# A four-layer graph network on one core: neighbour lists made a whole graph earlier, and first-attention scores moved from VectorE to ScalarE and TensorE

## The chip, the cores and the metric

The kernel runs on one core of a Trainium2 chip. The core has TensorE (PE: matmuls; PEld is its weight load), VectorE (DVE), ScalarE (ACT), GpSimd (POOL, which here issues the indirect gathers) and SyncE (SP, which here issues the plain loads and stores). The metric is the device time of one launch in microseconds (us). Durations and waits are read from one profiled execution.

## The reference

Eight graphs of N = 1024 nodes with C = 128 channels go through four layers, each applied as `x = x + layer(relu(layernorm(x)), adj)`. What matters here:

```
# layer 0: of the first 25 neighbours (by index) of each node, the maximum of their rows; then a linear layer
scores = where(adj != 0, -arange(N), -inf);  idx = top_k(scores, 25)
agg = max over the listed rows of h (0 joins in where degree <= 25);  out = relu([h, agg] @ W + b)
# layer 1: attention, softmax over axis 1 (the rows i)
e = leaky_relu(s1[i] + s2[j], 0.2);  att = softmax(where(adj > 0, e, -9e15), axis=1);  out = elu(att @ hW)
# layer 2: attention, softmax over the last axis;  layer 3: two graph convolutions with elu
```

Layer 0 needs a list per graph (which 25 rows each node gathers), made from the adjacency alone. The lists therefore can be made at any time before the gather. Layer 1 takes its softmax down the columns, so the kernel holds its scores transposed, with `leaky_relu` and the mask transposed as well.

## The kernel before

Each engine runs its own program, written out by hand, and the engines wait for one another through counting semaphores. A graph is held as eight tiles of 128 nodes. There is one `iteration(g, q)` per graph `g` on each engine (q is g's parity, which picks one of two buffers): graphs 0 to 3 in a loop of two trips with two graphs each, 4 to 7 written out. Within an engine everything goes in the order in which it is written.

- **Lists.** DVE makes them: `select_pass` (12 passes for each adjacency tile, L692 to L733), `spread` and `pick` (L745 to L775), `classes`, `place`, `mark` (which builds `onehot` in the memory of `maskT`), two short TensorE steps (`rank`, `sort_lists`), and `list_nodes` (L807), which writes `order[q]`. In `iteration(g)` these steps stand for graph g + 2, spread between the layers of graph g, and the first tiles of graph g + 3 at its end.
- **Gathers.** POOL's `gather(g + 1)` runs beside iteration g: 122 indirect DMAs (`gather_slot`, L395) and eight scatters (`scatter_best`, L403). It waits for `lists_ready` and for the stored rows (`h0_stored`). DVE's `reduce(g + 1, t)` (L816) takes the maximum of each tile's rows as soon as they land, and a scatter waits for its reduce.
- **Rows that are gathered.** `normalise0(g + 2)` (ACT, L519) makes them from x; its moments come from DVE's third `norm` of iteration g (`coming`), and SP's `store_h0` puts them in memory.
- **Layer 0.** TensorE transposes the graph's rows into psB, ACT copies them (`hT`, L564), then TensorE transposes the whole mask (`transpose_mask`, 64 blocks, L1153) and ACT copies that (`move_maskT`, L505). After this come bias and x-half of the linear layer (L1196, L1199), the transposed aggregate (L1094) and its half (L1207). DVE adds the result to x (L937).
- **Layer 1.** `project` makes row scores in psC, column scores in psD and the projected nodes in psA; ACT copies the last to `gn` (L479). For each tile, DVE's `leaky` (L831) writes psA from psC, DVE's `masked` (L845) adds `maskT` and takes the row minimum, ACT takes the exponential (`softmax`, L489), DVE inverts the sum (L882), ACT scales `gn` (`scale_rows`, L499), TensorE adds into psB (L1218). psA is one buffer, so the next `leaky` follows `masked`. Three select passes stand in each tile's turn.
- Layers 2 and 3 are touched only by which graph's list steps stand in them, and by where `normalise0` stands.

Of the kernel before, what the change touches and what calls it, by code (L numbers as in the profile page):

```python
# [5 lines left out]
ALU = mybir.AluOpType  # L6
# [8 lines left out]
P = 128  # L15
# [19 lines left out]
def gnn_stack(nc, x, adj, L0_gnn_W, L0_gnn_b, L1_gnn_W, L1_gnn_a, L2_gnn_W, L2_gnn_a,  # L35
# [15 lines left out]
    with ExitStack() as ctx:  # L51
# [26 lines left out]
        score_w = sb("score_w", [P, 4, P], F32)  # L78
# [23 lines left out]
        order = [sb(f"order{q}", [P, T, KINDS], U32) for q in range(2)]  # L102
        atleast = sb("atleast", [P, T, KINDS + 1], BF16)
# [10 lines left out]
        maskT = sb("maskT", [P, T, N], BF16)  # L114


        onehot = maskT[:, :, :].bitcast(F16)
# [35 lines left out]
        psDb = psD[:, :].bitcast(BF16).rearrange("p (h t i) -> p h t i", h=2, t=T)  # L153
# [11 lines left out]
        dve_turn = sem("dve_turn")  # L165
        pe_turn = sem("pe_turn")
# [29 lines left out]
        maskT_ps = sem("maskT_ps")  # L196
        maskT_sb = sem("maskT_sb")
# [47 lines left out]
        def _(sp):  # L245
# [70 lines left out]
            for t in range(2, T):  # L316
                load_adj(1, t)
            for t in range(5):
                load_adj(2, t)
# [3 lines left out]
            def iteration(g, q, left=3):  # L323
                o = 1 - q
                if left >= 1:
                    for t in range(3):
                        load_kinds(g + 1, t)
                if left >= 2:
                    load_adj(g + 2, 5)
                    load_adj(g + 2, 6)  # L330
                    sp.wait_ge(h0T_ps, g + 1)
                    sp.sem_inc(sp_turn, 1)
                    load_x0(g + 2, q)
                    load_adj(g + 2, 7)
                if left >= 3:
                    for t in range(3):
                        load_adj(g + 3, t)
# [7 lines left out]
                if left >= 3:  # L345
                    load_adj(g + 3, 3)
                    load_adj(g + 3, 4)
# [119 lines left out]
        def _(act):  # L467
            def projections(g, layer):
# [4 lines left out]
                act.wait_ge(rows_ps, 2 * g + 1 + layer)  # L473

                nc.scalar.mul(rowneg02[:, :], psC[:, :], SLOPE)
                act.wait_ge(columns_ps, 2 * g + 1 + layer)
                nc.scalar.mul(colneg[:, :], psD[:, 0:T], SLOPE - 1.0).then_inc(scores_sb, 1)
# [23 lines left out]
            def move_maskT(g):  # L501

                for t in range(T):
                    act.wait_ge(maskT_ps, 8 * g + t + 1)
                    nc.scalar.copy(maskT[:, :, t * P:(t + 1) * P], psDb[:, t % 2]).then_inc(maskT_sb, 1)  # L505
# [56 lines left out]
            def iteration(g, q, left=3):  # L562
# [7 lines left out]
                if left == 0:  # L570
                    move_maskT(g)
                if left >= 1:
                    normalise_x(g, q, 1)
                projections(g, 0)
                for t in range(T):
# [24 lines left out]
                if left >= 2:  # L600
                    normalise0(g + 2, q)
# [21 lines left out]
            score_w_v = score_w[:, :, :].rearrange("p (l a) c -> p l a c", l=2)  # L623
            nc.scalar.mul(score_w_v[:, :, 0, :], turned[:, :, 0, :], -1.0)
# [13 lines left out]
        def _(dve):  # L638
# [166 lines left out]
            def list_nodes(g, q):  # L805
                dve.wait_ge(lists_ps, g + 1)
                V.tensor_scalar(order[q][:, :, :], sorted_keys, -1.0, float(N), ALU.mult, ALU.add).then_inc(lists_ready, 1)  # L807
# [15 lines left out]
            def leaky(g, layer, t):  # L823

                if layer == 0:

                    if t == 0:
                        dve.wait_ge(proj_sb, 2 * g + 1)
                    else:
                        dve.wait_ge(score_ready, 16 * g + t)  # L830
                    return step(V.scalar_tensor_tensor(out=psA[:, :], in0=psC[:, :], scalar=colneg[:, t:t + 1],  # L831
                                                       in1=rowneg02[:, :], op0=ALU.add, op1=ALU.min))
                if t >= 2:
                    dve.wait_ge(score_ready, 16 * g + 8 * layer + t - 1)
# [3 lines left out]
            def masked(g, layer, t, made):  # L838
# [5 lines left out]
                dve.wait_ge(dve_step, made)  # L844
                V.tensor_tensor_reduce(out=score[:, t % 2, :], in0=((tmp, hcT)[t % 2] if layer else psA)[:, :], in1=(maskT, mask)[layer][:, t, :],  # L845
                                       scale=1.0, scalar=3e38, op0=ALU.add, op1=ALU.min,
                                       accum_out=negmax[:, t:t + 1]).then_inc(score_ready, 1)

            def attention(g, q, layer, ahead):

                if layer == 0:
                    along = [(5 + i % 2, i // 2) for i in range(2 * PASSES)]
                else:
                    along = [(7, i) for i in range(PASSES)]
                made = leaky(g, layer, 0)
                for t in range(T):
                    if layer == 0:
                        if ahead:  # L860
                            for tile, n in along[3 * t:3 * t + 3]:
                                select_pass(g + 2, q, tile, n)
                        masked(g, layer, t, made)
                        if 1 <= t < T - 1:
                            invert_sum(g, t - 1)
                        made = leaky(g, layer, t + 1) if t + 1 < T else None
                    else:
                        after = leaky(g, layer, t + 1) if t + 1 < T else None
                        masked(g, layer, t, made)
                        made = after  # L870
                        if ahead:
                            for tile, n in along[3 * t:3 * t + 3]:
                                select_pass(g + 2, q, tile, n)
                            if t == 4:
                                spread(q, 1)
                            if t >= 5:
                                pick(q, 1, ((0, 1), (2, 3), (4, 5, 6))[t - 5])
# [47 lines left out]
            def iteration(g, q, left=3):  # L925
# [5 lines left out]
                V.tensor_scalar(flat(mask[:, :, :]), flat(kinds[:, :, :]), 0.0, BIG, ALU.is_le, ALU.mult).then_inc(mask_ready, 1)  # L931
# [357 lines left out]
```

## Time and profile before

| | us |
|---|---|
| median of 3 runs | 1772.61 (1769.63 to 1774.36) |
| the profiled execution, its own time | 1772.13 |
| its span, first to last instruction | 1770.0 |
| busy: DVE | 1325.9 (75%) |
| busy: POOL | 1077.8 (61%) |
| busy: PE | 955.1 (54%) |
| busy: ACT | 677.0 (38%) |

No engine is busy throughout. The first 255 us prepare lists for graphs 0 and 1 and gather graph 0; then eight iterations follow, each begun by DVE's first mask (L931). Busy shares are averages over stages with different limits, so the argument goes stage by stage, by what each engine waited for. The mean granted TensorE clock is 0.834 of full speed, where 0.5 is 1.2 GHz and 1.0 is 2.4 GHz.

### The profile page before, as it was taken

What the parts mean: (1) busy time and instruction counts of PE and PEld (TensorE: products, weight loads), DVE (VectorE), ACT (ScalarE), POOL (GpSimd) and SP (SyncE); (2) the same over time, 40 slices, a digit from 0 to 9 for tenths busy, and PEclk for the clock granted to TensorE, in tenths of its full rate; (3) what the DMA queues carried; (4) which work ended last, traced back from release to release, by engine and by line L of the source; (5) the groups of instructions that cost most, each with busy time, mean ns of one, the idle gap of its engine ahead of it and who ended that gap; (6) DMA issues with size and microseconds to landing.
All of it is one profiled execution on the core that took longest, in us unless ns stands there. A gap on an engine that the chain in (4) does not pass through costs nothing.

```text
span 1770.0 us, 19879 instructions
## 1 busy us (share of the span) xinstructions
PE 955.1 (54%) x5846; PEld 637.7 (36%) x5862; DVE 1325.9 (75%) x3574; ACT 677.0 (38%) x1118; POOL 1077.8 (61%) x1056
## 2 busy tenths in 40 slices
PE   0000013357754775477645774378546864877477
PEld 0000013155422643264414542264326441734163
DVE  6894635799689986999689968998789548744662
ACT  2100012245433553345433553346334543544343
POOL 0177777775677747774777667775777577740000
PEclk9999996878876886788886887789778888888789
DMA  6143324222632255224532263215421432130000
GB/s 217 61 134 74 96 82 127 51 62 81 212 76 62 48 183 135 54 58 127 167 77 62 66 226 76 62 48 176 131 53 46 121 109 51 50 100 16 0 1 12
DMA packets 95530, 158.80 MB, mean 90 GB/s; under 512 B 20326, under 2 KB 62316, under 8 KB 95340
## 3 DMA queue, kind: packets, MB, share of 16 engines
q0 software_dynamic: 33280, 68.22, 16.1%
q1 hardware_dynamic: 62060, 88.62, 14.9%
q14 instruction: 141, 1.16, 0.2%
q8 instruction: 49, 0.80, 0.2%
HBM read 144.18 MB, written 12.58 MB: 89 GB/s over the span
## 4 chain that ended last, share of the span: by engine, by line
DVE 31%; POOL 22%; PE 18%; issue 16%; ACT 7%; DMA 4%; SPq 1%; POOLq 0%; DVEq 0%; ACTq 0%
POOL gath L395 22%; DVE best L816 4%; PE psA L1125 4%; DVE score L845 4%; PE psB L1218 4%; DVE stats L675 2%; DVE found L775 2%; DVE top L773 2%; ACT hn L528 2%; PE psA L1184 2%; DVE tmp L835 2%; DMA h_rows<-h 1%; PE psB L1094 1%; DMA gath<-h_rows,order 1%; DVE found L758 1%
## 5 line engine op out<-in xcount | busy, mean ns | idle before, releaser
L395 POOL DMA_INDIRECT gath<-h_rows,order x976 | 1005.4, 1030 | 441.0 <-issue 353.4
L816 DVE TENSOR_REDUCE best<-gath 128x128 f32<-128x3200 f32 (+3 forms) x64 | 221.8, 3477 | 110.4 <-DMA gath<-h_rows,order 109.1
L489 ACT ACTIVATE prob<-score,negmax 128x1024 f32<-128x1024 f32 x128 | 147.0, 1148 | 285.6 <-DVE negmax L845 156.8
L1218 PE MATMUL psB<-prob,gz 128*128 128x512 f32 x256 | 146.2, 705 | 172.2 <-ACT gz L499 172.2
L1094 PE MATMUL psB<-ident,hn 128*128 128x128 f32 x192 | 52.1, 427 | 247.2 <-ACT hn L528 230.0
L1125 PE MATMUL psA<-mask,score 128*128 128x512 bf16 x752 | 164.9, 379 | 0.8
L528 ACT ACTIVATE hn<-xs,shift,root 128x128 f32<-128x128 f32 x168 | 66.9, 480 | 216.3 <-DVE shift L688 216.3
L1218 PEld LDWEIGHTS psB<-prob,gz 128*128 128x128 f32 x256 | 50.5, 216 | 262.8 <-ACT prob L489 210.5
L1184 PE MATMUL psA<-gn,probT 128*128 128x128 f32 x1024 | 136.2, 292 | 0.0
L1184 PEld LDWEIGHTS psA<-gn,probT 128*128 128x128 f32 x1024 | 130.4, 207 | 0.7
L1094 PEld LDWEIGHTS psB<-ident,hn 128*128 128x128 f32 x192 | 33.8, 214 | 261.2 <-ACT hn L528 219.9
L1125 PEld LDWEIGHTS psA<-mask,score 128*128 128x128 bf16 x768 | 75.1, 98 | 96.6 <-issue 8.0
L831 DVE SCALAR_TENSOR_TENSOR psA<-psC,colneg,rowneg 128x1024 f32<-128x1024 f32 x64 | 82.4, 1288 | 32.4 <-ACT gn L479 32.1
L403 POOL DMA_INDIRECT agg_rows<-best,order x64 | 69.3, 1083 | 56.5 <-DVE best L816 41.3
L729 DVE MAX8 chosen<-key 128x8 f32<-128x256 f32 x256 | 98.2, 415 | 1.3
L1153 PE MATMUL psD<-ident_bf,mask 128*128 128x128 bf16 x512 | 48.1, 257 | 84.3 <-DVE mask L931 72.0
L505 ACT COPY maskT<-psD 128x1024 bf16<-128x1024 bf16 x64 | 60.1, 1035 | 75.7 <-PE psD L1153 75.7
L845 DVE CUSTOM_DVE_ANT_0 score<-psA,maskT 128x1024 f32<-128x1024 f32 x64 | 77.7, 1214 | 0.5
L731 DVE MATCH_REPLACE8 key<-chosen,key 128x256 f32<-128x256 f32 x192 | 77.3, 408 | 0.0
L937 DVE SCALAR_TENSOR_TENSOR xs<-psA,xs 128x512 f32<-128x512 f32 x16 | 11.1, 692 | 86.0 <-PE psA L1207 85.5
L1153 PEld LDWEIGHTS psD<-ident_bf,mask 128*128 128x128 bf16 x512 | 37.9, 117 | 95.9 <-DVE mask L931 74.8
L1076 PE MATMUL psB<-ident,prob 128*128 128x128 f32 x256 | 41.4, 314 | 53.7 <-ACT prob L489 53.3
(151 smaller groups left out, 2044.3 us busy)
## 6 DMA issues: line engine op xcount, KB each, us to landing
raw<-in_adj_dram SPq DMA_DIRECT2D x64, 512.0 KB, 4.1
kraw<-in_adj_dram SPq DMA_DIRECT2D x64, 512.0 KB, 5.8
gath<-h_rows,order POOLq DMA_INDIRECT x976, 2.6
h<-in_x_dram SPq DMA_DIRECT2D x8, 512.0 KB
h_rows<-h SPq DMA_DIRECT2D x8, 512.0 KB, 8.4
xs<-in_x_dram SPq DMA_DIRECT2D x8, 512.0 KB
hn<-agg_rows SPq DMA_DIRECT2D x8, 512.0 KB, 5.9
out_dram<-xs SPq DMA_DIRECT2D x8, 512.0 KB
```

The source lines that it names most:

```text
L395: return nc.gpsimd.indirect_dma_start(out=dst, out_offset=None, in_=h0_rows[q][:, :], in_offset=bass.IndirectOffsetOnAxis(ap=order[q][:, t ...
L489: nc.scalar.activation(prob[:, t % 2, :], score[:, t % 2, :], ACT.Exp, bias=negmax[:, t:t + 1], scale=-1.0, accum_out=total[:, t:t + 1]).t ...
L528: last = nc.scalar.activation(hn[:, t, :], xs[q][:, t, :], ACT.Identity, bias=shift[:, 0, t:t + 1], scale=root[:, 0, t:t + 1])
L729: last = V.max(chosen[q][:, t, eight], keys)
L816: V.tensor_reduce(out=best[:, t, :], in_=rows.rearrange("p (s c) -> p c s", c=C), axis=AX_X, op=ALU.max).then_inc(reduced, 1)
L831: return step(V.scalar_tensor_tensor(out=psA[:, :], in0=psC[:, :], scalar=colneg[:, t:t + 1], in1=rowneg02[:, :], op0=ALU.add, op1=ALU.min))
L845: V.tensor_tensor_reduce(out=score[:, t % 2, :], in0=((tmp, hcT)[t % 2] if layer else psA)[:, :], in1=(maskT, mask)[layer][:, t, :], scale ...
L1094: last = nc.tensor.transpose(dst[:, t * P:(t + 1) * P], src[:, t * P:(t + 1) * P], ident[:, :])
L1125: last = nc.tensor.matmul(psA[:, COLS[h]], parts[:, k, t * P:(t + 1) * P], mask[:, t, COLS[h]], start=(k == 0 and t == 0), stop=(k == 2 an ...
L1153: last = nc.tensor.transpose(psDb[:, t % 2, j], mask[:, t, j * P:(j + 1) * P], ident_bf[:, :])
L1184: last = nc.tensor.matmul(psA[:, t * P:(t + 1) * P], probT[:, t % 2, j * P:(j + 1) * P], gn[:, j, :], start=(j == 0), stop=(j == T - 1))
L1218: last = nc.tensor.matmul(psB[:, cols], gz[:, t % 2, :], prob[:, t % 2, cols], start=(t == 0), stop=(t == T - 1))
```

## The change

The list steps in iteration g now serve graph g + 3 (the early tiles: g + 4), so one more graph is listed ahead of the loop. Because `order[q]` is still in use by a gather then, `list_nodes` writes a new buffer `listed`, and in the next iteration `hand_over` copies it to `order` and gives `lists_ready`. The moments of the coming rows move from the third norm to the second, and `normalise0` from the third layer to just behind the second projections.

In layer 1, ACT's `bend` writes relu(0.8 (row + column)) per tile, and TensorE's `straight` writes 0.2 row minus the mask into psA or psD in turn: two 512-column fp32 matmuls with a fifth matrix in `score_w`, and eight bf16 matmuls that put the mask in transposed. `masked` then combines the two. `leaky` for layer 1, `transpose_mask`, `move_maskT` and layer 1's scaled rows (L475) go. `onehot` has memory of its own.

```diff
@@ sync, iteration
-                    load_adj(g + 2, 5)
-                    load_adj(g + 2, 6)
+                    load_adj(g + 3, 5)
+                    load_adj(g + 3, 6)
...
                     load_x0(g + 2, q)
+                if left >= 3:
+                    load_adj(g + 3, 7)
+                if left >= 2:
+                    store_h0(g + 2, q)
...
-                    sp.wait_ge(reduced, 8 * g + 8)
-                    sp.sem_inc(sp_turn, 1)
-                    store_h0(g + 2, q)
@@ scalar
+            def bend(g, t):
+                if t >= 2:
+                    act.wait_ge(score_ready, 16 * g + t - 1)
+                nc.scalar.activation((tmp, hcT)[t % 2][:, :], psC[:, :], ACT.Relu, bias=colneg[:, t:t + 1]).then_inc(bend_sb, 1)
...
-                if left >= 1:
-                    move_maskT(g)
...
+                bend(g, 0)
+                bend(g, 1)
                 for t in range(T):
                     softmax(g, 0, t)
-                    if t >= 1:
-                        scale_rows(g, t - 1)
-                scale_rows(g, T - 1)
+                    if t + 2 < T:
+                        bend(g, t + 2)
+                    scale_rows(g, t)
...
                 projections(g, 1)
+                if left >= 2:
+                    normalise0(g + 2, q)
@@ vector
+            def hand_over(g, q):
+                dve.wait_ge(agg_scattered, 16 * T * (g + 1))
+                dve.sem_inc(dve_turn, 1)
+                V.tensor_copy(order[q][:, :, :], listed[:, :, :]).then_inc(lists_ready, 1)
...
+            def attention1(g, q, ahead):
+                along = [(5 + i % 2, i // 2) for i in range(2 * PASSES)]
                 for t in range(T):
+                    masked(g, 0, t)
+                    if ahead:
+                        for tile, n in along[3 * t:3 * t + 3]:
+                            select_pass(g + 3, 1 - q, tile, n)
+                    if t + 1 < T:
+                        invert_sum(g, t)
...
+                if left >= 3:
+                    select(g + 3, o, (3, 4))
+                dve.wait_ge(x_in, 16 * g + 16)
                 if left >= 2:
-                    select(g + 2, q, (3, 4), range(0, 8))
-                dve.wait_ge(x_in, 16 * g + 16)
+                    hand_over(g, q)
...
                 norm(q, left)
                 if left >= 1:
                     reduce(g + 1, 0)
-                if left >= 2:
-                    select(g + 2, q, (3, 4), range(8, PASSES))
...
-                norm(q, left)
                 if left >= 2:
-                    spread(q, 0)
-                    pick(q, 0)
+                    dve.wait_ge(x0_in, 16 * g + 48)
+                norm(q, left, coming=left >= 2)
+                if left >= 3:
+                    spread(o, 0)
+                    pick(o, 0)
@@ vector, ahead of the loop
             reduce(0, 3)
-            select(2, 0, (2,))
-            for t in range(4, T):
-                reduce(0, t)
+            select(2, 0, (2, 3))
+            reduce(0, 4)
+            select(2, 0, (4, 5))
+            reduce(0, 5)
+            spread(0, 0)
+            pick(0, 0)
+            reduce(0, 6)
+            select(2, 0, (6, 7))
+            reduce(0, 7)
+            spread(0, 1)
+            pick(0, 1)
+            classes(2, 0)
+            mark(place(2))
+            select(3, 1, (0, 1))
+            step(list_nodes(2, listed))
+            select(3, 1, (2,))
@@ tensor
+            def straight(g, t):
+                line = (psA, psD)[t % 2]
...
+                    pe.wait_ge(score_ready, 16 * g + t - 1)
+                for h in range(2):
+                    nc.tensor.matmul(line[:, COLS[h]], score_w[:, 4, :], hT[:, COLS[h]], start=True, stop=False, skip_group_check=True)
+                for i in range(T):
+                    last = nc.tensor.matmul(line[:, i * P:(i + 1) * P], mask[:, i, t * P:(t + 1) * P], ident_bf[:, :],
+                                            start=False, stop=True, skip_group_check=True)
+                last.then_inc(line_ps, 1)
...
-                if left >= 1:
-                    transpose_mask(g)
...
                 project(g, 0)
+                straight(g, 0)
+                straight(g, 1)
                 for t in range(T):
+                    if t + 2 < T:
+                        straight(g, t + 2)
                     pe.wait_ge(prob_sb, 16 * g + t + 1)
                     pe.wait_ge(gz_ready, 8 * g + t + 1)
```

At the start of an iteration TensorE had this order before (h_0 is the graph's rows, b_row and w the bias and weights of layer 0; L1151 and L1194 are waits):

```order
L1076 MATMUL psB<-ident,h_0 128x128 x8
L1148 ISA
L1153 MATMUL psD<-ident_bf,mask 128x128 x16
L1151 ISA
L1153 MATMUL psD<-ident_bf,mask 128x128 x8
```

and now has this (L1221 is the wait for ACT's copy of the transposed rows):

```order
L1097 MATMUL psB<-ident,h_0 128x128 x8
L1221 ISA
L1223 MATMUL psA<-b_row,ones 128x512
L1226 MATMUL psA<-w,hT 128x128 x4
L1223 MATMUL psA<-b_row,ones 128x512
L1226 MATMUL psA<-w,hT 128x128 x4
L1227 ISA
```

The linear layer moved up to stand directly behind that copy. In layer 1 TensorE had before, from the projected nodes (psA<-w,hT) on:

```order
L1108 MATMUL psD<-score_w,hT 128x1 x8
L1111 MATMUL psA<-w,hT 128x128 x8
L1214 REGISTER_ALU
L1218 MATMUL psB<-prob,gz 128x512 x2
L1214 REGISTER_ALU
L1218 MATMUL psB<-prob,gz 128x512 x2
```

and now the products of `straight` (L1179, L1181) run two tiles ahead of those with prob (L1246):

```order
L1132 MATMUL psA<-w,hT 128x128 x8
L1171 ISA
L1179 MATMUL psA<-hT,score_w 128x512 x2
L1181 MATMUL psA<-ident_bf,mask 128x128 x8
L1179 MATMUL psD<-hT,score_w 128x512 x2
L1181 MATMUL psD<-ident_bf,mask 128x128 x8
L1177 REGISTER_ALU
L1179 MATMUL psA<-hT,score_w 128x512 x2
L1181 MATMUL psA<-ident_bf,mask 128x128 x8
L1243 ISA
L1246 MATMUL psB<-prob,gz 128x512 x2
```

Ten matmuls came in ahead of each pair that stood there. On DVE, at the same start of an iteration, the mask was followed by eight passes of two tiles, and now it is followed by twelve and by `hand_over` (the end of that stretch; L945, L815 and L949 are waits, the last for TensorE's result):

```order
L735 MATCH_REPLACE key<-chosen,key 128x256 x2
L733 MAX chosen<-key 128x8 x2
L945 ISA
L815 ISA
L817 CAST order<-listed 128x208
L949 ISA
L950 SCALAR_TENSOR_TENSOR xs<-psA,xs 128x512
```

The last four passes stood behind the reduce of tile 0 before, and now stand ahead of the addition to x.

## Rows read from the trace of the kernel before

**Rows 1.** Waits of DVE: what waited, for what, us in total, times, longest.

```profile
DVE best L816 <- DMA gath<-h_rows,order: 109.1, 14, 15.5
DVE xs L937 <- PE psA L1207: 85.5, 12, 17.2
```

**Rows 2.** DVE's timeline, iteration starts: start, us, engine, line, op, tiles, count [idle before].

```profile
462.46 2.28 DVE L931 TENSOR_SCALAR mask<-kinds 128x8192 bf16<-128x8192 bf16 x1
656.96 2.29 DVE L931 TENSOR_SCALAR mask<-kinds 128x8192 bf16<-128x8192 bf16 x1 [3.25 <-remote]
1231.36 2.28 DVE L931 TENSOR_SCALAR mask<-kinds 128x8192 bf16<-128x8192 bf16 x1
1420.96 2.28 DVE L931 TENSOR_SCALAR mask<-kinds 128x8192 bf16<-128x8192 bf16 x1
1602.31 2.29 DVE L931 TENSOR_SCALAR mask<-kinds 128x8192 bf16<-128x8192 bf16 x1
```

**Rows 3.** POOL's timeline, the end of one gather and the next one's start.

```profile
625.66 1.11 POOL L403 DMA_INDIRECT agg_rows<-best,order  x1 [0.89 <-DVE best L816]
638.84 0.98 POOL L395 DMA_INDIRECT gath<-h_rows,order  x1 [12.07 <-issue]
```

**Rows 4.** DVE's timeline, layer 0's addition in iterations 1, 6 and 7.

```profile
480.28 0.69 DVE L937 SCALAR_TENSOR_TENSOR xs<-psA,xs 128x512 f32<-128x512 f32 x1 [9.51 <-PE psA L1207]
1440.48 1.52 DVE L937 SCALAR_TENSOR_TENSOR xs<-psA,xs 128x512 f32<-128x512 f32 x2 [17.23 <-PE psA L1207]
1616.83 1.51 DVE L937 SCALAR_TENSOR_TENSOR xs<-psA,xs 128x512 f32<-128x512 f32 x2 [12.23 <-PE psA L1207]
```

**Rows 5.** TensorE's timeline, the linear layer in iteration 7.

```profile
1605.58 2.07 PE L1196 MATMUL psA<-b_row,ones 1*128 1x512 f32 x2 [1.10 <-ACT hT L564]
```

**Rows 6.** One 2 us window there: PE, PEld, DVE, ACT, POOL busy, PE clock, DMA share, GB/s.

```profile
1608.00:1610.00 2.00, 2.00 (x9) 1.78 (x9) 0.00 (x0) 0.00 (x0) 0.00 (x0) 0.50 0.00 0
```

**Rows 7.** TensorE's timeline, matmuls of the new steps' shapes, and of layer 1.

```profile
507.78 3.75 PE L1218 MATMUL psB<-prob,gz 128*128 128x512 f32 x4 [10.34 <-ACT gz L499]
533.94 3.70 PE L1218 MATMUL psB<-prob,gz 128*128 128x512 f32 x8 [1.98 <-ACT gz L499]
616.54 1.88 PE L1121 MATMUL psD<-hT,conv_w 128*128 128x512 f32 x4
1617.45 1.06 PE L1153 MATMUL psD<-ident_bf,mask 128*128 128x128 bf16 x16
```

**Rows 8.** Timelines of ACT (gn) and DVE (reduces behind layer 1), iterations 1 and 6.

```profile
497.48 1.01 ACT L479 COPY gn<-psA 128x1024 f32<-128x1024 f32 x1 [1.72 <-PE psA L1111]
533.71 9.74 DVE L816 TENSOR_REDUCE best<-gath 128x128 f32<-128x3200 f32 x2
1488.99 9.56 DVE L816 TENSOR_REDUCE best<-gath 128x128 f32<-128x3200 f32 x2
```

**Rows 9.** DVE's timeline ahead of the loop.

```profile
66.05 0.23 DVE L752 CAST whole<-chosen 128x75 int32<-128x75 f32 x1
76.27 3.26 DVE L802 TENSOR_SCALAR maskT<-countdown,position 128x1024 f16<-128x1024 f16 x8
183.51 0.75 DVE L709 TENSOR_SCALAR pairs<-raw 128x512 bf16<-128x512 int32 x2
192.38 0.35 DVE L807 TENSOR_SCALAR order<-psC 128x208 uint32<-128x208 f32 x1
200.09 0.42 DVE L709 TENSOR_SCALAR pairs<-raw 128x512 bf16<-128x512 int32 x1
213.16 2.73 DVE L816 TENSOR_REDUCE best<-gath 128x128 f32<-128x1536 f32 x1 [7.03 <-DMA gath<-h_rows,order]
254.75 2.28 DVE L931 TENSOR_SCALAR mask<-kinds 128x8192 bf16<-128x8192 bf16 x1
```

**Rows 10.** Moments of the coming rows (DVE) and their normalising (ACT), iteration 1.

```profile
604.06 1.63 DVE L675 BATCH_NORM_STATS2 stats<-h 128x6 f32<-128x128 f32 x8
619.23 3.19 ACT L519 ACTIVATE h<-h,shift,root 128x128 f32<-128x128 f32 x8
```

More of the change, by code:

```diff
@@ L317, in _, with iteration @@
                 load_adj(1, t)
+            for t in range(T):
+                load_adj(2, t)
             for t in range(5):
-                load_adj(2, t)
+                load_adj(3, t)
             load_x(1, 1)
             load_agg(0, first=True)
-            def iteration(g, q, left=3):
-                o = 1 - q
+            def iteration(g, q, left=4):
                 if left >= 1:
@@ L843, in masked @@
                     dve.sem_inc(dve_turn, 1)
[L844 to L849, printed above, removed]
-                if layer == 0:
-                    along = [(5 + i % 2, i // 2) for i in range(2 * PASSES)]
-                else:
-                    along = [(7, i) for i in range(PASSES)]
-                made = leaky(g, layer, 0)
-                for t in range(T):
[L859 to L877, printed above, removed]
@@ new lines, in attention1, with attention2 @@
+            def attention1(g, q, ahead):
+                along = [(5 + i % 2, i // 2) for i in range(2 * PASSES)]
+                for t in range(T):
+                    masked(g, 0, t)
[4 more added lines that the diff above has]
+                        invert_sum(g, t)
+            def attention2(g, q, ahead):
+                along = [(7, i) for i in range(PASSES)]
+                made = leaky(g, 0)
+                for t in range(T):
+                    after = leaky(g, t + 1) if t + 1 < T else None
+                    masked(g, 1, t, made)
+                    made = after
+                    if ahead:
+                        for tile, n in along[3 * t:3 * t + 3]:
+                            select_pass(g + 3, 1 - q, tile, n)
+                        if t == 4:
+                            spread(1 - q, 1)
+                        if t >= 5:
+                            pick(1 - q, 1, ((0, 1), (2, 3), (4, 5, 6))[t - 5])
@@ L923, in norm, with iteration @@
                     last.then_inc(hn_ready, 1)
-            def iteration(g, q, left=3):
+            def iteration(g, q, left=4):
                 X = flat(xs[q][:, :, :])
@@ L974, in iteration @@
                 dve.wait_ge(scores_sb, 2 * g + 2)
-                attention(g, q, 1, left >= 2)
+                attention2(g, q, left >= 3)
                 dve.wait_ge(score_ready, 16 * g + 16)
                 V.tensor_scalar(flat(mask[:, :, :]), flat(kinds[:, :, :]), 1.0, None, ALU.is_equal).then_inc(mask_ready, 1)
-                if left >= 2:
-                    classes(g + 2, q)
+                if left >= 3:
+                    classes(g + 3, o)
                 if left >= 1:
@@ L988, in iteration @@
                 link(last)
-                if left >= 2:
-                    dve.wait_ge(x0_in, 16 * g + 48)
-                norm(q, left, coming=left >= 2)
-                if left >= 2:
-                    placed_at = place(g + 2)
+                norm(q, left)
+                if left >= 3:
+                    placed_at = place(g + 3)
                 dve.wait_ge(degree_ps, g + 1)
@@ L1000, in iteration @@
                 split(g, 0)
-                if left >= 2:
+                if left >= 3:
                     mark(placed_at)
@@ L1044, in _ @@
             mark(place(0))
-            list_nodes(0, 0)
+            list_nodes(0, order[0]).then_inc(lists_ready, 1)
             head(1, 1)
@@ L1186, in attend, with iteration @@
                 last.then_inc(ctx_done, 1)
-            def iteration(g, q, left=3):
+            def iteration(g, q, left=4):
                 pe.wait_ge(h0_ready, g + 1)
```

127 lines of the change are left out of this document (61 added, 66 removed).

## The prediction

> **What bounds the kernel now.** I read three views: what DVE waited for, then DVE's timeline cut at the first mask of each iteration, then POOL's timeline between two gathers. Two of DVE's waits stand out [rows 1]: 85.5 us for layer 0's product on TensorE, and 109.1 us for gathered rows. Of the second, most lies in iteration 0 and ahead of it, where POOL has just started. Iterations 1 to 4 run from 462.46 to 1231.36 [rows 2], 192.2 us each. In iteration 1 no reduce waits for a gather; POOL instead stands idle for 12.07 us between one gather and the next [rows 3], and its last scatter had to wait for DVE. So in the middle of the run the loop is set by DVE and the chain through TensorE and ACT, and POOL has slack. A wait of POOL's that goes is worth nothing there by itself.
>
> **The change part by part**, in the profiled execution's own time (span 1770.0, execution 1772.13, close to the median of 1772.61).
>
> *Layer 0, without the mask's transposes.* DVE's addition comes 17.8 us after the iteration's start in iteration 1 (480.28 - 462.46), 19.5 in iteration 6 [rows 2, 4]. TensorE does 64 mask transposes before the linear layer there. Iteration 7 is written without them at this place, and so shows the new order already: 1616.83 - 1602.31 = 14.5 us. I take 14.5 for iterations 1 to 6. DVE's own work ahead of the addition, mask 2.3, two tiles of select 8.9 (192.38 - 183.51) [rows 9] and `hand_over` (0.4, as L807), is 11.6, so it hides. Its four added passes cost nothing where they now stand. If TensorE were quicker they would be the bound at about 11.9.
>
> In iteration 7 that stretch runs at a granted clock of 0.50, 1.2 GHz, with TensorE busy without a gap [rows 5, 6]. The Trainium skill, "TensorE: Matmul & The Clock Gate", Part 1, says that the slow clock is the default and that activity releases it. By that rule this busy stretch would have reached 2.4 GHz; the row shows that it did not, and the row decides the sum. By the rule it would be a rival, below.
>
> *Layer 1.* DVE loses one pass over each tile, ACT gains one of about 1.0 (as the copy of as many columns of PSUM) [rows 8]. TensorE is the new limit, as its turn of a tile below is longer than theirs. `straight` is two fp32 512-column matmuls, as L1121: 1.88 us, and eight bf16 ones of 128 columns, as L1153: 1.06 for sixteen, 0.53 to 0.6 for eight [rows 7]. That is 2.45. The product with prob is 1.85 (3.70 for two). Eight tiles take 8 x 4.3 = 34.4 us from the moment that `gn` is copied (498.49), against 39.1 before (533.94 + 3.70 - 498.49): this path gets shorter but is not the one that ends last. That one is DVE's: the last `masked` waits for the eighth `straight`, which by the order stands behind eight of them and five products, 8 x 2.45 + 5 x 1.85 = 28.9; with 1.4 for `masked` itself 30.3, and 2.5 for the mask and an inversion before the two reduces (9.7 us, DVE) can start. `gn` is ready 18.2 us after the addition, so the reduces start 51.0 after it, against 53.4 before (533.71 - 480.28) [rows 4, 8]: 2.4 us won. In iterations 5 and 6 DVE has no select passes to do between. Iteration 6 shows what that was worth: reduces at 48.5 (1488.99 - 1440.48). There the same 51.0 is 2.5 us lost. Bounds for `straight`: 1.88 at the least (its mask part wholly beside the rest) and 3.75 + 1.06 at 1.2 GHz. I take the 2.45 as the rows just before that place run at the high clock, and the gap before it is only the 1 us of the copy.
>
> *The lists.* In the loop list work only changes its graph, and `hand_over` is in the shade above. The moments of the coming rows (1.6 us) [rows 10] move from the third norm to the second, both on the path: nothing. `normalise0` (3.2 us of ACT) goes into ACT's wait ahead of the second attention, where DVE does spread, pick and a reduce: nothing, except in iteration 5, which has no spread and pick left; 2 us there. SP's `store_h0` now waits for it ahead of the loads of g + 4's first tiles and of `kinds` 3 to 5, which are needed only at the end of the iteration. What it buys is that the next gather starts right behind the last scatter, 12 us sooner: that takes away the few us for which reduces waited in iterations 3 to 5, which I do not count in iterations 1 to 4, since iteration 1 had none.
>
> *Ahead of the loop.* Graph 2's five further tiles go between reduces that wait (7.03 us at one of them, up to 15.5 in all) [rows 1, 9], so they hide. What stands behind the last reduce does not: spread, pick, classes, place and mark as at 66.05 to 79.53, 13.5; two tiles of select 8.9; the list 0.4; one tile 6.0 (200.09 to 206.13, where the wait of 7.03 begins) [rows 9]. That is 28.8, so iteration 0 starts at 283.6 rather than 254.75. But the old iteration 0 took 207.7 us, being held up by gathers, which are not later now: the new one is 11.8 to the addition (DVE's bound here) and then the rest of an ordinary iteration.
>
> *The sum.* From the addition to the end of iteration 1 it was 653.7 - 480.28 = 173.4 (656.96 less the loop's jump of 3.25); less 2.4 it is 171.0. Iteration 1 starts at 283.6 + 11.8 + 171.0 = 466.4 (+3.9). Iterations 1 to 4 take 14.5 + 171.0 + 0.8 (the jump, once in four) = 186.3 each, 5.9 less than 192.2: iteration 5 starts at 1211.6. Iteration 6 was 181.35 [rows 2]; less 5.0 in layer 0, plus 2.5: 178.9. Iteration 5 is like it, plus 1.6 and 2: 182.5 (189.6 before, with list work that it no longer has). Iteration 7 starts at 1573.0. It took 167.7 to the end. It gains some 2 us in layer 1 and loses about as much because its projections no longer follow warm on the transposes: 167.7. The span ends at 1740.7; with the 2.1 us around it **1743 us**, 1.6% less.
>
> **The rivals.**
>
> *TensorE warm in layer 0.* With the rule of the page, or simply because other iterations differ from the seventh, the addition comes at DVE's 11.9: 2.6 us less in six iterations, and the reduces behind layer 1 may start 2 us sooner if the mask part of `straight` hides: 1743 - 16 - 12 = **1715**. For it: TensorE runs at full speed in iteration 1's layer 1 once it is going. Against: the clock in [rows 6].
>
> *TensorE slow in layer 1* (the slower side). If the first `straight` steps run at 1.2 GHz, as the first product of layer 1 does now (3.75 instead of 1.85) [rows 7], three of them and one product, 9.2 us of work, cost 9.2 more in all eight iterations: 1743 + 74 = **1817**. It decides against the change from 29 / 8 = 3.6 us of such work per graph, or if a tile's `straight` takes 0.5 us more than I think. For it: every first product is slow now. Against: it follows 10.34 us of idle time, the new one about 1.
>
> *The start is not absorbed.* If iteration 0 is as long as now behind its later start, because the gather of graph 1 slows beside more DVE work, 25 us of the gain go: **1768**. Against: that gather follows the scatters of graph 0, which the change leaves where they are, so its tiles land when they did.
>
> *POOL takes over.* The lists do what they say, but gathers become the bound: POOL's turn of a graph is at most 192.2 - 12.07 = 180 us [rows 2, 3], less again by what it waits for the last reduces, under the 182 to 186 of the sum. So this only floors the gain. If DVE's path were 10 us shorter than I have it, the time would be near **1690**.
>
> **How the numbers follow.** The forecast has 0.56, its own range 1725 to 1763. TensorE warm 0.17, slow in layer 1 0.14, the start not absorbed 0.08, POOL's floor 0.05. The range 1703 to 1790 leaves out the far ends of the slow case and of the floor. A measurement of this kernel tells about 0.3%, 5 us, from no change. Faster than 1767: 0.51 of the forecast's, 0.17, 0.05, and 0.02 of the start's: 0.75. Within 0.3%: 0.09. Slower: 0.16, the slow clock nearly alone.
>
> **What would show it.** The addition of layer 0 at 14 to 15 us behind the first mask, with TensorE at 0.50 before it; L1179 and L1181 at 2.4 to 2.6 us a tile with no gaps and a clock of 1.0; reduces behind layer 1 at 51 us; iteration 0 starting near 284 and iteration 1 near 466; POOL's gap of 12 us gone while it waits longer for the last reduces. A granted clock of 0.5 in layer 1, or reduces that wait for gathers again in iterations 1 to 4, would make the prediction wrong.

## The result, and the profile after

The changed kernel takes **1724.89 us** (median of 4 runs, 1722.27 to 1726.99) against 1771.71 of the kernel before, measured beside it. The ratio is 0.9734, 95% interval 0.9719 to 0.9749: 2.7% faster. 1743 was forecast, with a range of 1703 to 1790, which holds it; it lies at the lower end of the forecast's own range, 1725 to 1763. The profiled execution has a span of 1720.5 us, 20 less than the sum of 1740.7.

Three of DVE's waits over the whole run (what, for what, us, times, longest), answers to [rows 1]:

```profile
DVE score L852 <- PE psA L1181: 77.3, 13, 11.7
DVE best L826 <- DMA gath<-h_rows,order: 54.1, 11, 15.8
DVE xs L950 <- PE psA L1234: 48.4, 12, 12.1
```

The wait for gathered rows has halved (109.1 to 54.1), and none of it is left in iterations 1 to 4. The wait for layer 0's product has lost 37 us. In their place there is a wait for `straight` (L1181). The chain that ended last has TensorE at its head now, and half of POOL's share has gone (shares of the span, first before, then after):

```profile
DVE 31%; POOL 22%; PE 18%; issue 16%; ACT 7%; DMA 4%; SPq 1%; POOLq 0%; DVEq 0%; ACTq 0%
PE 38%; DVE 29%; POOL 11%; issue 11%; ACT 8%; DMA 2%; SPq 1%; POOLq 0%; DVEq 0%; ACTq 0%
```

DVE's timeline, first masks of iterations 1, 2, 5, 6 and 7, layer 0's addition in iterations 1 and 6, and the reduces behind layer 1 there, answers to [rows 2, 4, 8]:

```profile
470.34 2.28 DVE L942 TENSOR_SCALAR mask<-kinds 128x8192 bf16<-128x8192 bf16 x1
484.78 0.69 DVE L950 SCALAR_TENSOR_TENSOR xs<-psA,xs 128x512 f32<-128x512 f32 x1 [2.98 <-PE psA L1234]
534.87 5.62 DVE L826 TENSOR_REDUCE best<-gath 128x128 f32<-128x3200 f32 x1
657.34 2.50 DVE L942 TENSOR_SCALAR mask<-kinds 128x8192 bf16<-128x8192 bf16 x1 [2.75 <-remote]
1207.70 2.29 DVE L942 TENSOR_SCALAR mask<-kinds 128x8192 bf16<-128x8192 bf16 x1
1383.02 2.28 DVE L942 TENSOR_SCALAR mask<-kinds 128x8192 bf16<-128x8192 bf16 x1
1397.29 0.69 DVE L950 SCALAR_TENSOR_TENSOR xs<-psA,xs 128x512 f32<-128x512 f32 x1 [11.98 <-PE psA L1234]
1445.56 5.60 DVE L826 TENSOR_REDUCE best<-gath 128x128 f32<-128x3200 f32 x1
1553.49 2.28 DVE L942 TENSOR_SCALAR mask<-kinds 128x8192 bf16<-128x8192 bf16 x1
```

The addition stands 484.78 - 470.34 = 14.4 us behind the first mask, the reduces 534.87 - 484.78 = 50.1 behind the addition (48.3 in iteration 6). The table sets each stretch of the span against the forecast. Its last two columns are kernels with one half of the change each, from the first two experiments below.

| us, from first mask to first mask | before | forecast | after | scores only | lists only |
|---|---|---|---|---|---|
| start of iteration 0 | 254.75 | 283.6 | 287.5 | 254.0 | 286.3 |
| iteration 0 | 207.7 | 182.8 | 182.8 | 207.2 | 190.0 |
| iterations 1 to 4, sum | 768.9 | 745.2 | 737.4 | 766.2 | 760.7 |
| iteration 5 | 189.6 | 182.5 | 175.3 | 189.9 | 178.6 |
| iteration 6 | 181.35 | 178.9 | 170.5 | 181.4 | 173.7 |
| iteration 7, to the end | 167.7 | 167.7 | 167.0 | 167.1 | 170.9 |
| span | 1770.0 | 1740.7 | 1720.5 | 1765.8 | 1760.2 |

POOL's timeline, the last two scatters of a graph and the next gather's start, answers to [rows 3]:

```profile
624.65 0.97 POOL L404 DMA_INDIRECT agg_rows<-best,order  x1 [8.26 <-DVE best L826]
626.50 1.11 POOL L404 DMA_INDIRECT agg_rows<-best,order  x1 [0.88 <-DVE best L826]
630.14 0.98 POOL L396 DMA_INDIRECT gath<-h_rows,order  x1 [2.52 <-issue]
```

The gap of 12.07 us is 2.52 now, and POOL waits 8.26 and 0.88 us for the last two reduces instead.

TensorE's timeline in layer 1, one tile (L1179, L1181, L1246) and the start of the next, and the window around it (columns as in [rows 6]):

```profile
520.02 1.88 PE L1179 MATMUL psD<-hT,score_w 128*128 128x512 f32 x4
521.73 0.61 PE L1181 MATMUL psD<-ident_bf,mask 128*128 128x128 bf16 x8
522.18 1.94 PE L1246 MATMUL psB<-prob,gz 128*128 128x512 f32 x4
523.95 1.88 PE L1179 MATMUL psA<-hT,score_w 128*128 128x512 f32 x4
```

```profile
503.00:538.00 35.00, 32.02 (x128) 15.28 (x128) 25.22 (x56) 21.66 (x35) 27.10 (x26) 1.00 0.28 65
```

A tile takes 523.95 - 520.02 = 3.93 us, without a gap, at a granted clock of 1.00. The durations shown overlap a little: from start to start they are 1.71, 0.45 and 1.77.

### The profile page after: what moved, and what is told of

It is laid out like the page before. It is cut to its first block, busy times and chain, and to the rows that moved or that the text cites. A ratio compares the mean times of both kernels' runs of the same rounds, so it can differ in the third digit from the quotient of the medians.

```text
span 1720.5 us, 20466 instructions
## 1 busy us (share of the span) xinstructions
PE 1044.4 (61%) x6118; PEld 687.1 (40%) x6118; DVE 1255.2 (73%) x3516; ACT 674.5 (39%) x1112; POOL 1083.1 (63%) x1056
## 3 DMA queue, kind: packets, MB, share of 16 engines
q14 instruction: 141, 1.16, 0.2%
## 4 chain that ended last, share of the span: by engine, by line
PE 38%; DVE 29%; POOL 11%; issue 11%; ACT 8%; DMA 2%; SPq 1%; POOLq 0%; DVEq 0%; ACTq 0%
POOL gath L396 11%; PE psA L1146 8%; PE psB L1246 4%; DVE score L857 3%; PE psA L1179 3%; DVE stats L679 3%; PE psD L1179 3%; ACT hn L530 3%; PE psA L1213 3%; DVE best L826 3%; PE psB L1115 2%; DVE found L779 2%; DVE top L777 2%; PE psC L1126 2%; PE psA L1223 2%
## 5 line engine op out<-in xcount | busy, mean ns | idle before, releaser
L826 DVE TENSOR_REDUCE best<-gath 128x128 f32<-128x3200 f32 (+3 forms) x64 | 222.5, 3490 | 54.6 <-DMA gath<-h_rows,order 54.1
L491 ACT ACTIVATE prob<-score,negmax 128x1024 f32<-128x1024 f32 x128 | 147.0, 1149 | 146.8 <-DVE negmax L857 72.1
L1146 PE MATMUL psA<-mask,score 128*128 128x512 bf16 x768 | 168.4, 379 | 0.0
L1213 PE MATMUL psA<-gn,probT 128*128 128x128 f32 x1024 | 132.6, 287 | 0.0
L1246 PE MATMUL psB<-prob,gz 128*128 128x512 f32 x256 | 124.0, 612 | 11.4 <-ACT gz L501 11.4
L852 DVE CUSTOM_DVE_ANT_0 score<-tmp,psA 128x1024 f32<-128x1024 f32 x32 | 39.1, 1221 | 88.7 <-PE psA L1181 77.3
L566 ACT COPY hT<-psB 128x1024 f32<-128x1024 f32 x8 | 8.1, 1013 | 203.0 <-PE psB L1097 203.0
L517 ACT CAST kinds<-kraw 128x1024 bf16<-128x1024 int32 x64 | 63.5, 1047 | 13.5 <-DMA kraw<-in_adj_dram 13.5
L1179 PE MATMUL psA<-hT,score_w 128*128 128x512 f32 x128 | 61.4, 602 | 8.8 <-ACT gn L481 8.8
L542 ACT ACTIVATE prob<-psD,conv_negb 128x512 f32<-128x512 f32 x32 | 22.0, 687 | 113.9 <-PE psD L1160 113.9
```

The costliest lines, as they stand in the source:

```text
L491: nc.scalar.activation(prob[:, t % 2, :], score[:, t % 2, :], ACT.Exp, bias=negmax[:, t:t + 1], scale=-1.0, accum_out=total[:, t:t + 1]).t ...
L826: V.tensor_reduce(out=best[:, t, :], in_=rows.rearrange("p (s c) -> p c s", c=C), axis=AX_X, op=ALU.max).then_inc(reduced, 1)
L1146: last = nc.tensor.matmul(psA[:, COLS[h]], parts[:, k, t * P:(t + 1) * P], mask[:, t, COLS[h]], start=(k == 0 and t == 0), stop=(k == 2 an ...
L1179: nc.tensor.matmul(line[:, COLS[h]], score_w[:, 4, :], hT[:, COLS[h]], start=True, stop=False, skip_group_check=True)
L1213: last = nc.tensor.matmul(psA[:, t * P:(t + 1) * P], probT[:, t % 2, j * P:(j + 1) * P], gn[:, j, :], start=(j == 0), stop=(j == T - 1))
L1246: last = nc.tensor.matmul(psB[:, cols], gz[:, t % 2, :], prob[:, t % 2, cols], start=(t == 0), stop=(t == T - 1))
```

## Experiments

All times are compared with the changed kernel's 1725. Each ratio is against runs of the kernel before that were made beside it (medians 1771.9 to 1775.7).

**One half of the change at a time.** Against the changed kernel, the first of the two keeps the new scores and makes the lists as before:

```diff
-                            select_pass(g + 3, 1 - q, tile, n)
+                            select_pass(g + 2, q, tile, n)
...
-                if left >= 2:
-                    hand_over(g, q)
```

> The first attention's new scores (ACT's Relu, TensorE's rows and mask in PSUM, no mask transposes), with the lists and normalise0 as before. My theory, that the two halves need each other: DVE's path gets 5 to 6 us shorter per iteration, but a gather still starts only behind the list made at the end of the iteration, so its rows come no sooner and the reduces behind the first attention (or tile 3's) now wait for them, 4 to 7 us per iteration; the iterations of the loop stay near 190 us and the whole is 1762 to 1768. Rival, that the scores carry the gain by themselves: iterations 1 to 4 near 186, no gather waits, the whole near 1735 or less. In both the addition of layer 0 stands 14.5 us behind the first mask.

Measured: 1768.38, ratio 0.9976 (0.9964 to 0.9989), 4 us won: just above the theory's 1762 to 1768, far from the rival's 1735. Layer 0's addition comes at 14.1 to 15.1 us in iterations 1 to 7, and the first of the reduces behind layer 1 at 63 to 65 us into the iteration where it was 68 to 71. Then DVE's timeline shows (second of those reduces, iterations 1, 2 and 3):

```profile
538.33 4.00 DVE L818 TENSOR_REDUCE best<-gath 128x128 f32<-128x2304 f32 x1 [7.10 <-DMA gath<-h_rows,order]
730.57 4.01 DVE L818 TENSOR_REDUCE best<-gath 128x128 f32<-128x2304 f32 x1 [4.97 <-DMA gath<-h_rows,order]
922.44 4.00 DVE L818 TENSOR_REDUCE best<-gath 128x128 f32<-128x2304 f32 x1 [8.56 <-DMA gath<-h_rows,order]
```

What the scores win, DVE loses again in waiting for rows that land no sooner than they did. Over the run this wait grows from 109.1 to 147.0 us:

```profile
DVE best L818 <- DMA gath<-h_rows,order: 147.0, 17, 16.5
```

The second has the lists of the changed kernel and the first attention of the kernel before:

```diff
-                attention1(g, q, left >= 3)
+                dve.wait_ge(maskT_sb, 8 * g + T)
+                dve.wait_ge(scores_sb, 2 * g + 1)
+                attention(g, q, 0, left >= 3)
...
+                if left >= 1:
+                    transpose_mask(g)
...
-                straight(g, 0)
-                straight(g, 1)
```

> The lists a whole graph sooner and normalise0 with the second norm, with the first attention as before (DVE's leaky pass, mask transposes by TensorE). My theory: POOL's gap between two gathers goes, but iterations 1 to 4 have few gather waits to lose, so they stay at 190 to 191.5 us; iteration 0 starts near 284 and is some 20 us shorter, iterations 5 and 6 lose list work and the gather waits of 5.70 and part of 9.45: the whole 1755 to 1765. Rival, that the lists carry the gain: 1740 or less with iterations 1 to 4 at 186 or less.

Measured: 1763.3, ratio 0.9955 (0.9941 to 0.9968), 8 us won, as expected. Iterations 1 to 4 take 190.2 on average, and the wait for gathered rows is down to 38.2, all of it ahead of iteration 0:

```profile
DVE best L824 <- DMA gath<-h_rows,order: 38.2, 6, 15.9
```

So the halves bring 4 and 8 us apart and 47 together: they need each other. The scores make room on DVE's path that only rows which land sooner let it use.

**Is TensorE layer 1's limit?** One run issues the fp32 pair of `straight` twice; a second leaves one of the two out, and with it half of the rows' scores. The first:

```diff
-                for h in range(2):
+                for h in (0, 1, 0, 1):
                     nc.tensor.matmul(line[:, COLS[h]], score_w[:, 4, :], hT[:, COLS[h]], start=True, ...
```

> The changed kernel with the two fp32 matmuls of straight issued twice for every tile (the second pair writes the same again, so nothing is left out). In the changed kernel a tile of the first attention takes 3.94 us, with TensorE busy back to back: 1.72 and 0.44 of straight, 1.77 of the product. Theory, that TensorE sets the pace there: a tile takes 3.94 + 1.72 = 5.66, the reduces behind it start some 13 us later than at 49 to 50, and the whole takes 8 x 13 = 104 us more, some 1820 to 1835. Rival, that DVE or ACT set it and TensorE has slack: less than 30 us more, below 1755.

Measured: 1829.36, ratio 1.032 (1.0295 to 1.0345). TensorE's timeline, the same line in two tiles:

```profile
527.41 3.60 PE L1179 MATMUL psD<-hT,score_w 128*128 128x512 f32 x8
533.06 3.60 PE L1179 MATMUL psA<-hT,score_w 128*128 128x512 f32 x8
```

533.06 - 527.41 = 5.65 a tile, and 104 us in all for eight graphs. Every microsecond that TensorE gets more to do in layer 1 is on the path. The second:

```diff
-                for h in range(2):
-                    nc.tensor.matmul(line[:, COLS[h]], score_w[:, 4, :], hT[:, COLS[h]], start=True, ...
+                nc.tensor.matmul(line[:, COLS[0]], score_w[:, 4, :], hT[:, COLS[0]], start=True, ...
...
-                                            start=False, stop=True, skip_group_check=True)
+                                            start=(i >= T // 2), stop=True, skip_group_check=True)
```

> The changed kernel with one of the two fp32 matmuls of straight in each tile (half of the rows are left out of the first attention's scores). If TensorE alone sets the pace there, a tile takes 3.94 - 0.86 = 3.08 us and the reduces come 6 to 7 us sooner; iterations 1 to 4 then meet the gathers (180 us of POOL's turn, as the prediction bounds it) and the whole is 1695 to 1710. Rival, that DVE's or ACT's chain through a tile stands right behind TensorE: a tile of 3.6 us or more, the whole not below 1715.

Measured: 1710.23, ratio 0.9648 (0.9625 to 0.967): just above the upper edge of what was expected. A tile takes 3.08 (two tiles of TensorE's timeline):

```profile
511.53 1.02 PE L1178 MATMUL psD<-hT,score_w 128*128 128x512 f32 x2
514.61 1.02 PE L1178 MATMUL psA<-hT,score_w 128*128 128x512 f32 x2
```

TensorE alone would give 0.86 x 8 = 6.9 us a graph. The reduces come 2.8 to 5.3 us sooner in iterations 1 to 4, so something else stands close behind it. The mean there is 182.2, 2.1 less than the changed kernel's 184.3: in two of the four a reduce waits for rows again (2.18 and 1.16), and in iterations 5 and 6 up to 10.10 us. Of the 15 us won, 7.0 come in iteration 7, which gathers nothing.

**Why does TensorE stay at 1.2 GHz in layer 0?** The bias matmuls there use one row of the array. The run uses all, with zeros below the bias:

```diff
...
-                    nc.tensor.matmul(psA[:, COLS[h]], ones[0:1, :], b0_row[0:1, :], start=True, ...
+                    nc.tensor.matmul(psA[:, COLS[h]], ones[:, :], b0_row[:, :], start=True, ...
```

> The changed kernel with one edit: the four bias matmuls of layer 0 use all 128 rows of the array (the bias in row 0, zeros below) where they used one. In the changed kernel these take 2.07 us for two of 512 columns at a granted clock of 0.50, and the linear layer's next ones, with all rows, 2.08 us for eight. Theory, that a matmul on one row counts for little in what the clock is granted by: the clock in that stretch rises, the addition of layer 0 comes at DVE's own 11.4 to 12 us, and the time is 10 to 20 us less than the changed kernel's 1725, 1705 to 1715. Rival, that the clock there follows from what went before (idle time and short groups of transposes), whatever the rows: the clock stays at 0.50, the addition at 14.4 and the time at 1725, within 5 us.

Measured: 1712.73, ratio 0.9675 (0.9654 to 0.9696), 12 us less than the changed kernel. TensorE's timeline in iteration 2, first of the changed kernel, then of this one:

```profile
660.25 2.07 PE L1223 MATMUL psA<-b_row,ones 1*128 1x512 f32 x2 [1.10 <-ACT hT L566]
662.25 2.08 PE L1226 MATMUL psA<-w,hT 128*128 128x128 f32 x8
664.25 2.07 PE L1223 MATMUL psA<-b_row,ones 1*128 1x512 f32 x2
666.26 2.08 PE L1226 MATMUL psA<-w,hT 128*128 128x128 f32 x8
```

```profile
655.62 2.08 PE L1224 MATMUL psA<-b_row,ones 128*128 128x512 f32 x2 [1.10 <-ACT hT L567]
657.49 1.92 PE L1227 MATMUL psA<-w,hT 128*128 128x128 f32 x8
659.20 1.68 PE L1224 MATMUL psA<-b_row,ones 128*128 128x512 f32 x2
660.72 1.05 PE L1227 MATMUL psA<-w,hT 128*128 128x128 f32 x8
```

Both start slow. With all rows the second eight of L1227 take 1.05 us, with one row 2.08. The granted clock around the second eight shows the same (the changed kernel first; the clock is the last column but two):

```profile
665.00:669.00 4.00, 4.00 (x15) 2.75 (x14) 3.89 (x16) 0.00 (x0) 3.08 (x4) 0.50 1.02 365
```

```profile
660.00:664.00 4.00, 3.76 (x28) 3.14 (x27) 3.76 (x16) 1.07 (x2) 3.08 (x4) 0.94 0.99 380
```

In iterations 1 to 7 the addition moves from 13.7 to 14.6 us to 11.2 to 12.4. In iterations 3 and 4 it waits for TensorE no longer and comes at DVE's own bound, 11.4, as in the changed kernel's iteration 0; in 5 to 7, where DVE has no select passes left, it still waits 8.7 to 10.2 us. Iterations 1 to 4 take 182.2 on average. Iterations 5 and 6 win nothing (175.1 and 172.9): their last reduces wait 10.57 and 9.26 us for rows, and TensorE then stands idle for 3.64 and 2.18. Of the 12 us, 3.5 lie ahead of iteration 0 in the profile. Its start lies between 284.0 and 289.8 us in the versions of the changed kernel shown here, so that part may be chance. This version beats both kernels.

**Is the last reduce's wait for rows on the path?** In iteration 6 the last reduce waits 7.98 us after and 9.45 before. Both kernels were run without six of the eight row gathers of the last graph's last tile, and so leave out rows that this tile's output needs:

```diff
-                for s in range(slots):
+                for s in range(slots if few is None else few):
...
+                    gather_tile(g, q, t, first, 2 if short and t == T - 1 else None)
```

> The changed kernel without 6 of the 8 row gathers of the last graph's last tile (the output of that tile is left out of account); nothing else is moved. In the changed kernel iteration 6's last reduce waits 7.98 us for these rows. Theory, that this wait stands on the path, which the prediction priced at nothing: the wait goes, iteration 6 falls from 170.5 to 163 to 167 us and the whole by 4 to 8 us, to 1717 to 1721. Rival, that TensorE and ACT set the end of the iteration beside the wait: iteration 6 within 1.5 us of 170.5 and the whole within 3 us of 1725.

Measured: 1725.1, ratio 0.9732 (0.9711 to 0.9754), no change; iteration 6 takes 170.7. The theory was wrong here. The wait goes, and DVE then waits for TensorE's product (L1149) instead (the last two reduces, which no longer wait, and what follows):

```profile
1522.50 4.07 DVE L829 TENSOR_REDUCE best<-gath 128x128 f32<-128x1152 f32 x2
1532.64 0.69 DVE L918 TENSOR_TENSOR aggT<-psA,probT 128x512 f32<-128x512 f32 x1 [6.07 <-PE psA L1149]
```

> The kernel before, without 6 of the 8 row gathers of the last graph's last tile (the output of that tile is left out of account). There iteration 6's last reduce waits 9.45 us for them, TensorE runs out of work for 3.61 us, and its next four matmuls take 3.63 us, as at 1.2 GHz, where the changed kernel's take 1.98. Theory, that of this wait only what goes beyond TensorE's own product is on the path, with the cold clock behind it: iteration 6 falls from 181.3 to 174 to 177 us, L1139 takes 2.0 to 2.1, and the whole is 4 to 7 us less. Rival, that the wait is hidden as it turned out in the changed kernel: iteration 6 within 1.5 us of 181.3.

Measured: 1769.45, ratio 0.9987 (0.9974 to 1.0001): 3 us less, where 4 to 7 were expected, and not clear of no change. In the profile iteration 6 falls from 181.35 to 174.9, as the theory has it. Its last reduce and TensorE's next two 512-column products, first of the kernel before, then of this run:

```profile
1572.57 1.87 DVE L816 TENSOR_REDUCE best<-gath 128x128 f32<-128x1024 f32 x1 [9.45 <-DMA gath<-h_rows,order]
1575.10 3.63 PE L1139 MATMUL psD<-aggT,conv_w 128*128 128x512 f32 x4 [3.61 <-DVE aggT L904]
1582.00 3.52 PE L1121 MATMUL psD<-hcT,conv_w 128*128 128x512 f32 x4
```

```profile
1566.84 1.95 DVE L819 TENSOR_REDUCE best<-gath 128x128 f32<-128x1024 f32 x1 [0.51 <-DMA gath<-h_rows,order]
1574.54 2.07 PE L1142 MATMUL psD<-aggT,conv_w 128*128 128x512 f32 x4
1580.33 1.88 PE L1124 MATMUL psD<-hcT,conv_w 128*128 128x512 f32 x4
```

The part of a wait that TensorE's product covers is free. The part beyond leaves TensorE idle for 3.61 us, and its next two products then take 3.63 and 3.52 instead of 2.07 and 1.88. That makes 6.8, near the 6.4 of iteration 6. The whole moved by less: iterations 1, 5 and 7 were 3.2, 1.6 and 3.1 longer in this profile. In iteration 7 the place is TensorE's layer 1. The third product there, of the kernel before and then of this run:

```profile
1651.59 1.96 PE L1218 MATMUL psB<-prob,gz 128*128 128x512 f32 x4 [1.77 <-ACT gz L499]
1649.41 3.75 PE L1221 MATMUL psB<-prob,gz 128*128 128x512 f32 x4 [1.77 <-ACT gz L502]
```

The granted clock is 1.00 in the first and 0.50 in the second. The row scores ahead of it took 1.98 and 3.23, so the two make up the 3.1. With the lists alone both took as long (3.75 and 3.25, iteration 7 170.9). Why the clock rose later in those two runs is open.

**What is the limit next?** The two edits that made the changed kernel faster, together:

> The bias matmuls on all 128 rows and one of straight's two fp32 matmuls left out (half of the rows are missing in the first attention's scores), together. Alone they brought the changed kernel from 1725 to 1712.7 (-12) and 1710.2 (-15). Theory, that gathers are the next limit: POOL's turn of a graph is 183 us less the 9.1 it still waits for the last two reduces, 174 to 175, and reduces in the middle of the iteration wait for rows; iterations 1 to 4 stop at 177 to 180 and the whole at 1702 to 1708. Rival, that DVE, TensorE and ACT still set the pace: the gains add up to 1698 or less, without gather waits of more than 3 us in iterations 1 to 4.

Measured: 1700.83, ratio 0.958 (0.9526 to 0.9633), between the theory's 1702 to 1708 and the rival's 1698, so both missed in the number. Iterations 1 to 4 stop at 181.6 on average, where either edit alone has 182.2, and in each the third reduce waits for rows (4.35, 2.58, 2.30 and 4.85; iteration 1 here, then the whole run, then the scatter at the end of that gather):

```profile
536.49 4.00 DVE L827 TENSOR_REDUCE best<-gath 128x128 f32<-128x2304 f32 x1 [4.35 <-DMA gath<-h_rows,order]
```

```profile
DVE best L827 <- DMA gath<-h_rows,order: 99.6, 17, 15.9
```

```profile
621.23 0.97 POOL L405 DMA_INDIRECT agg_rows<-best,order  x1 [5.14 <-DVE best L827]
```

DVE waits for POOL's rows in the middle of the iteration, and POOL for DVE's last reduces at its end. The chain that ended last goes through both (start, us, what; pieces from iteration 1):

```profile
532.70 3.58 DMA gath<-h_rows,order
618.35 3.96 DVE best L827 x2
623.08 1.11 POOL agg_rows L405
626.56 0.98 POOL gath L397
```

From the gather's start the chain runs along POOL to the third tile's rows, along DVE's iteration to its last two reduces, then by the last scatter to the next gather's start. The rows' landing and the last reduces stand in it in each of iterations 1 to 4; the changed kernel's chain holds no gather in these four. So the loop's limit is now a ring through both engines. It stops at 181.6, above the 177 to 180 that were expected from gathers. Outside the loop the edits still add up: iteration 7, which gathers nothing, takes 157.0 us (164.3 and 160.0 with one edit).

## Why the prediction was right, point by point

*Layer 0: right.* The addition came at 13.7 to 14.6 us in iterations 1 to 7, forecast 14.5. The bound by DVE, 11.9, is 11.4 in iteration 0. The clock was 0.50 as in [rows 6], and the rival in which TensorE is warm did not come. The run with the bias on all rows shows what it would have been worth: 12 us in all, of which 8.5 in the iterations, where 16 was put for them.

*Layer 1: right in its limit, a little too dear.* TensorE sets the pace, as the doubled pair shows. But a tile was put at 2.45 + 1.85 = 4.3, the sum of durations that stand alone [rows 7]; in a row they overlap, and a tile takes 3.93. The reduces come 49 to 50 us behind the addition, not 51, and 48.3 in iteration 6, where a loss of 2.5 against 48.5 was forecast and none came. The slower rival did not come: the first `straight` of every iteration took 1.98 us, 1.10 behind the copy.

*The scores' share: right, on a condition that the prediction did not state.* With the lists in place the scores take 760.7 - 737.4 = 23.3 us out of iterations 1 to 4; 5.9 x 4 = 23.6 was forecast for the whole change there. Without the lists the scores take 2.7. The prediction costed each part beside the kernel before and called the 12 us of lead worth nothing there. That was nearly so for the lists alone, but behind the shorter path the lead is what keeps the reduces from waiting.

*The lists in the last iterations: the mis-sized term.* The step is "Iteration 6 was 181.35; less 5.0 in layer 0, plus 2.5: 178.9", and iteration 5 "is like it". It took iteration 6 of the kernel before as free of gather waits. It held two, 9.45 us at the last reduce and 5.70 at the fourth:

```profile
1511.50 3.21 DVE L816 TENSOR_REDUCE best<-gath 128x128 f32<-128x1792 f32 x1 [5.70 <-DMA gath<-h_rows,order]
```

With the lists alone both are gone, and iteration 6 is 181.35 - 173.7 = 7.65 us shorter; the run without the last rows puts the last wait alone at 6.4 of it. Iteration 5 stood on the same base. There the lists bring 11.0, of which the sum had 7.1 - 2.5 = 4.6, so 6.4 were missing (the same figure by chance). Together 7.65 + 6.4 = 14 of the 20 us by which the span fell short of the forecast.

*The lists in the loop.* Counted at nothing; they bring 8.2 us in iterations 1 to 4. The waits of 3.06 and 1.21 that the kernel before had in iterations 3 and 4 are 4.3 of it. Most of the rest is in iterations 1 and 2, whose additions came 1.5 and 0.6 us sooner; in the kernel before that place varies between 16.3 and 18.45 over iterations 1 to 5. There it goes with TensorE's clock. In iteration 1 the mean granted clock over 8 us ahead of the addition was 0.79 before and 1.00 with the lists alone, and layer 1's second product took 3.74 and 1.96. Whether the lists caused that is not shown.

*Ahead of the loop: right, with some luck.* Iteration 0 starts at 287.5 (283.6 forecast): the work behind the last reduce took 28.8 us, as forecast, but that reduce came 3.8 us later than before, so graph 2's tiles did not hide wholly. Iteration 0 takes 182.8 (182.8). The start is absorbed, and iteration 1 begins at 470.3 where 466.4 was forecast. That 182.8 came out to the tenth is chance: a wait of 2.96 us for rows, which the sum did not have, made up for the shorter layer 1.

*POOL's floor.* The change does not reach it: in iteration 1 POOL still waits 9 us for the last two reduces. With both edits of the last experiment the gathers do set the loop, but as one half of a ring and at 181.6, not by POOL's turn alone as the rival had it.

## What to carry to other kernels

Price two halves of a change also with the other one in place: a lead that hides nothing today can be what a shorter path needs tomorrow. An iteration that serves as the base of a sum has to be searched for waits that the change will remove, before its length is taken over. In the one place measured here, a wait that another engine's work covers cost nothing up to the end of that work; beyond it, it cost its excess and the slow clock behind it.

## What the runs showed of the hardware that was not expected

With the bias on one row of TensorE's array the granted clock stayed at 0.50 through 8 us of matmuls without a gap (660.25 to 668.3). With the same matmuls on 128 rows it had risen by the second eight of the layer's own (1.05 us, where the first eight took 1.92). The number of rows changes nothing in how long the first pair takes at the slow clock (2.07 and 2.08 us); the clock rose behind the one and not behind the other. The Trainium skill, "TensorE: Matmul & The Clock Gate", Part 1, says that the slow clock is the default and that activity releases it. By the profile TensorE was busy in both (4.00 and 3.76 of the 4 us shown), with the same matmuls in the same order, so here the measurement decides: on one row they did not release it, on 128 rows they did.

After 3.61 us of idle time TensorE's next four matmuls took 3.63 us instead of 2.07, and the next such four 3.52 instead of 1.88. After 1.04 us idle at the same place in the changed kernel the first four took 1.98 and the next 1.88.
